# Causal attention of a two-layer decoder: another order of the instructions on all five engines

### What is the reference?

```python
# end of layer 0: each token takes its 4 expert rows, weighted, plus the residual
# layer 1, first sublayer (causal attention, H = 16, HD = 16, S = 64)
h = _layernorm(x)
qkv = (h @ w_qkv.T).reshape(16, 64, 3, H, HD)
q, k, v = qkv[:, :, 0], qkv[:, :, 1], qkv[:, :, 2]
scores = einsum('bthd,bshd->bhts', q, k) / sqrt(HD)
scores = where(causal, scores, -1e9)
ctx = einsum('bhts,bshd->bthd', softmax(scores), v)
x = x + ctx.reshape(16, 64, 256) @ w_o.T
```

### What was edited?

For the causal block each engine gets a list of its own. One step of the loop now reaches over four tiles: TensorE runs the product with V of tile n, the values of n+1, the queries and scores of n+2, and the transposed input and keys of n+3. Keys and queries signal apart, so that the masked keys (`k_mask`) need not wait for the queries. V is copied out of PSUM by ScalarE instead of VectorE. The gathers of a tile are issued in two halves, with the root of another tile between them, and one `product` per tile follows. The V buffer is filled by VectorE after the first statistics, the two 16-bit constants by ScalarE. The operations are the same.

```diff
 # GpSimd
-            if slots:
-                slots.fetch(pool, 1)
-            pool.memset(V2[:, :, :, :, :], 0.0).then_inc(zeroed, 1)
+            if not causal:
+                pool.memset(V2[:, :, :, :, :], 0.0).then_inc(zeroed, 1)
...
             if slots:
-
-                pool.wait_ge(zeroed, 3)
+                slots.fetch(pool, 1, 0)
                 for n in range(NT):
+                    if n + 1 < NT:
+                        slots.fetch(pool, n + 1, 1)
                     root(n)
                     if n + 2 < NT:
-                        slots.fetch(pool, n + 2)
-                        if n < 4:
-                            slots.rope.product(pool, (2, 3, 6, 7)[n])
-                for i in (0, 1, 4, 5):
-                    slots.rope.product(pool, i)
+                        slots.fetch(pool, n + 2, 0)
+                    slots.rope.product(pool, (2, 3, 6, 7, 0, 1, 4, 5)[n])
 # ScalarE
+            if causal:
+                act.activation(ident16[:, :], ident[:, :], ACT.Copy)
+                act.activation(cmask16[:, :, :], bcast(C["cmask"][:, :], 1, HG), ACT.Copy).then_inc(ready, 1)
+                for n in range(-3, TILES):
+                    at(n, ct_copy)
+                    at(n + 3, h_out)
+                    at(n + 1, pt_copy)
+                    at(n + 2, exps)
+                    at(n + 3, q_copy)
+                    at(n + 2, v_copy)
+                return
 # TensorE
+            def keys(n):
+                pe.wait_ge(hT_ok, n + 1)
+                if n:
+                    pe.wait_ge(k_out, n)
+                for g in range(DC):
+                    for c in range(DC):
+                        ins = pe.matmul(p_kg[:, g, :], of(n, "wk")[:, c, P * g:P * g + P], hT[:, n % 2, c, :], start=(c == 0), stop=(c == DC - 1))
+                ins.then_inc(k_ok, 1)
+
+            def queries(n):
+                if n:
+                    pe.wait_ge(q_out, n)
+                for g in range(DC):
+                    for c in range(DC):
+                        ins = pe.matmul(p_qg[:, g, :], of(n, "wq")[:, c, P * g:P * g + P], hT[:, n % 2, c, :], start=(c == 0), stop=(c == DC - 1))
+                ins.then_inc(qk_ok, 1)
...
-            pe.wait_ge(zeroed, 3)
             if causal:
                 pe.wait_ge(ready, 1)
+                for n in range(-3, TILES):
+                    at(n, pv)
+                    at(n + 2, queries)
+                    at(n + 1, values)
+                    at(n + 2, scores)
+                    at(n, turn_ctx)
+                    at(n + 3, turn)
+                    at(n + 1, turn_probs)
+                    at(n, project)
+                    at(n + 3, keys)
+                return
 # VectorE
+            if causal:
+                for n in range(-2, TILES + 2):
+                    at(n, k_mask)
+                    at(n + 1, norm_b)
+                    at(n - 2, o_norm)
+                    if n + 2 < TILES:
+                        slots.add(dve, n + 2)
+                    at(n, soft)
+                    at(n - 2, residual)
+                    at(n + 2, norm_a)
+                    if n == -2:
+                        dve.memset(V2[:, :, :, :, :], 0.0).then_inc(zeroed, 1)
+                        dve.wait_ge(zeroed, 1)
+                        for par in range(2):
+                            col = par * (HD + 1) + HD
+                            dve.memset(V2[64 * par:64 * par + 64, :, :, :, col:col + 1], 1.0).then_inc(zeroed, 1)
+                return
             dve.wait_ge(zeroed, 3)
-            if causal:
-
-                dve.tensor_copy(ident16[:, :], ident[:, :])
-                dve.tensor_copy(cmask16[:, :, :], bcast(C["cmask"][:, :], 1, HG)).then_inc(ready, 1)
 # the gather
-    def fetch(self, pool, n):
+    def fetch(self, pool, n, *halves):
+
         if n >= NROWS:
             pool.wait_ge(self.summed, K0 * (n - NROWS + 1))
-        for k in range(K0):
+        for k in [2 * half + i for half in halves or (0, 1) for i in range(2)]:
```

More of the change, by code:

```diff
@@ L175, in attention16 @@
          exp_ok, pt_ok, pt_out, o_ok, o_out, ct_ok, ct_out, proj_ok, zeroed, dve_step, max_ok,
-         dvar_ok, drstd_ok, r_step, l_step, res_ok, clip_ok, fin_ok, ready, xb_ok, hi_ok) = m.sems(
+         dvar_ok, drstd_ok, r_step, l_step, res_ok, clip_ok, fin_ok, ready, xb_ok, hi_ok, k_ok) = m.sems(
             tag, "var_ok rstd_ok hn_ok turned hT_ok qk_ok q_out k_out v_ok v_out s_ok s_out"
                  " exp_ok pt_ok pt_out o_ok o_out ct_ok ct_out proj_ok zeroed dve_step max_ok"
-                 " dvar_ok drstd_ok r_step l_step res_ok clip_ok fin_ok ready xb_ok hi_ok")
+                 " dvar_ok drstd_ok r_step l_step res_ok clip_ok fin_ok ready xb_ok hi_ok k_ok")
         if route:
@@ L186, in routed, with at @@
                 step(*more, n)
+        def at(n, step):
+            if 0 <= n < TILES:
+                step(n)
         block = m.stack.enter_context(nc.Block())
@@ L205, in _ @@
         def _(pool):
-            if slots:
-                slots.fetch(pool, 1)
-            pool.memset(V2[:, :, :, :, :], 0.0).then_inc(zeroed, 1)
[L210 to L213, removed]
+            if not causal:
+                pool.memset(V2[:, :, :, :, :], 0.0).then_inc(zeroed, 1)
+                pool.wait_ge(zeroed, 1)
+                for par in range(2):
+                    col = par * (HD + 1) + HD
+                    pool.memset(V2[64 * par:64 * par + 64, :, :, :, col:col + 1], 1.0).then_inc(zeroed, 1)
             def root(n):
@@ L317, in v_copy @@
                 act.wait_ge(v_ok, n + 1)
+                if causal and n == 0:
+                    act.wait_ge(zeroed, 3)
                 for b in range(2):
@@ L381, in turn @@
                 elif n >= 2:
-                    pe.wait_ge(v_out, n)
+                    pe.wait_ge(v_out, n - 1 if causal else n)
                 for c in range(DC):
@@ L399, in qk @@
                 ins.then_inc(qk_ok, 1)
-            def values(n):
-                if n == 0:
+            def keys(n):
[13 more added lines that the diff above has]
+                ins.then_inc(qk_ok, 1)
+            def values(n):
+                if causal:
+                    if n + 1 < TILES:
+                        pe.wait_ge(hT_ok, n + 2)
+                    else:
+                        pe.wait_ge(v_out, n)
+                elif n == 0:
                     pe.wait_ge(hT_ok, 2)
@@ L441, in turn_probs @@
                 pe.wait_ge(exp_ok, n + 1)
+                if causal and n:
+                    pe.wait_ge(pt_out, n)
                 for j in range(NP):
@@ L475, in _ @@
             wait_loaded(pe, 0)
-            pe.wait_ge(zeroed, 3)
             if causal:
                 pe.wait_ge(ready, 1)
+                for n in range(-3, TILES):
[9 more added lines that the diff above has]
+                return
+            pe.wait_ge(zeroed, 3)
             turn(0)
@@ L527, in norm_a @@
                 u = n % 2
-                if slots:
-                    slots.add(dve, n)
                 if n >= NT:
@@ L543, in k_mask @@
             def k_mask(n):
-                dve.wait_ge(qk_ok, n + 1)
+                dve.wait_ge(k_ok if causal else qk_ok, n + 1)
                 for g in range(DC):
@@ L560, in v_copy @@
                         dst_ = V2[64 * par:64 * par + 64, u, :, b, par * (HD + 1):par * (HD + 1) + HD]
-                        if causal:
[L562 to L565, removed]
+                        bias = of(n, "bv")[S * b:S * b + S, :].rearrange("p (n a d) -> p n a d", a=2, d=HD)[:, :, par, :]
+                        ins = dve.tensor_tensor(dst_, src, bias, ALU.add)
                 ins.then_inc(v_out, 1)
```

### Where does the old version spend its time?

How to read it: one execution, slowest core, us unless ns; L and a number is a source line. 1 busy time by engine, 2 the same in 40 slices (tenths; PEclk the granted TensorE clock), 3 DMA queues, 4 the chain that set the end, 5 groups by cost and what they waited for, 6 DMA issues and landing times. The chain is left out here.

```text
span 980.8 us, 15964 instructions
## 1 busy us (share of the span) xinstructions
PE 825.9 (84%) x5491; PEld 551.3 (56%) x5498; DVE 655.3 (67%) x1420; ACT 514.1 (52%) x1353; POOL 297.5 (30%) x254
## 2 busy tenths in 40 slices
PE   2898887469994287767999999997599999999997
PEld 2676665338883265633677777785334444444443
DVE  2774677749872377649989998873545555655654
ACT  1678764328764054524666666663534454455452
POOL 1111245720001644416555455430202222222220
PEclk9999997579997599969999999998589999999999
DMA  9960001228993211000000000001063344443331
GB/s 310 395 245 2 2 24 43 79 93 284 327 328 111 66 44 44 2 0 1 1 1 1 1 1 1 1 2 51 9 159 113 112 122 123 126 115 112 112 97 43
DMA packets 35402, 90.75 MB, mean 93 GB/s; under 512 B 6406, under 2 KB 8969, under 8 KB 34826
## 3 DMA queue, kind: packets, MB, share of 16 engines
q1 hardware_dynamic: 32266, 81.63, 25.7%
q0 software_dynamic: 3072, 8.30, 2.7%
HBM read 67.71 MB, written 22.29 MB: 92 GB/s over the span
## 5 line engine op out<-in xcount | busy, mean ns | idle before, releaser
L1260 POOL TENSOR_TENSOR m1ws<-m1raw,m1ws 128x768 f16<-128x768 f32 x33 | 55.0, 1668 | 219.1 <-ACT m1raw L1263 219.1
L1570 DVE TENSOR_TENSOR m1sg<-m1sg,m1Wb 128x512 f32<-128x512 f32 x66 | 61.1, 926 | 64.0 <-ACT m1sg L1488 53.1
L1492 ACT ACTIVATE m1ap<-m1ac 128x512 f16<-128x512 f32 x66 | 41.6, 630 | 116.3 <-DVE m1ac L1576 116.3
L1530 PE MATMUL m1pg<-m1hs,m1ws 128*128 128x512 f16 x396 | 97.6, 383 | 3.7 <-PEq L60 3.7
L1530 PE MATMUL m1pu<-m1hs,m1ws 128*128 128x512 f16 x396 | 97.6, 383 | 0.0
L1541 PE MATMUL m1py<-m1ap,m1ws 128*128 128x512 f16 x396 | 96.3, 379 | 1.2 <-DVE m1ap L1582 1.2
L892 POOL TENSOR_TENSOR xqr<-xqr,xt 128x512 f32<-128x512 f32 x48 | 71.1, 1489 | 35.8 <-DVE xt L1162 35.7
L1582 DVE TENSOR_TENSOR m1ap<-m1ac,m1ap 128x512 f16<-128x512 f32 x66 | 45.7, 692 | 45.9 <-ACT m1ap L1492 45.9
L1530 PEld LDWEIGHTS m1pg<-m1hs,m1ws 128*128 128x128 f16 x396 | 39.0, 99 | 51.6 <-issue 5.8
L1626 POOL DMA_INDIRECT rows<-slots_out,slot x32 | 32.7, 1021 | 114.0 <-DMA slots_out<-m0yo 101.5
L1530 PEld LDWEIGHTS m1pu<-m1hs,m1ws 128*128 128x128 f16 x396 | 39.1, 99 | 47.7 <-issue 1.6
(11 more groups left out here) (288 smaller groups left out, 1920.2 us busy)
## 6 DMA issues: line engine op xcount, KB each, us to landing
m1Wb<-wt_dram SPq DMA_DIRECT2D x66, 256.0 KB, 3.9
m1raw<-in_m_w SPq DMA_DIRECT2D x33, 384.0 KB, 4.2
slots_in<-m0h SPq DMA_DIRECT2D x1, 8192.0 KB, 25.9
m0rg<-in_m_wgu SPq DMA_DIRECT2D x16, 512.0 KB, 5.8
m0xg<-slots_in SPq DMA_DIRECT2D x32, 256.0 KB, 4.4
slots_out<-m0yo SPq DMA_DIRECT2D x32, 256.0 KB, 3.9
m0rd<-in_m_wd SPq DMA_DIRECT2D x8, 512.0 KB, 6.1
xwo<-in_x_wo SPq DMA_DIRECT2D x1, 2048.0 KB, 11.9
```

What stands on the lines that cost most here:

```text
L1260: pool.tensor_tensor(ws[:, u, 1, :], raw[:, u, :], ws[:, u, 0, :], ALU.subtract).then_inc(prep_ok, 1)
L1492: act.activation(ap[:, q, 0, :], ac[:, q, :], ACT.Copy).then_inc(ah_ok, 1)
L1530: ins = pe.matmul(bank[:, :], part(ws, u, sw, c, which), hs[:, sh, c, CH * q:CH * q + CH], start=(k == 0), stop=(k == 5))
L1570: dve.tensor_tensor(sg[:, q, :], sg[:, q, :], Wb[:, u, CH * q:CH * q + CH], ALU.mult).then_inc(sw_ok, 1)
```

### What were the times without the change?

| | us |
|---|---|
| median of three runs | 976.76 (974.58 to 977.16) |
| the profiled execution: its own time | 982.76 |
| its span in the trace | 980.8 |
| busy in the span: TensorE matmul | 825.9 (84%) |
| busy in the span: VectorE | 655.3 (67%) |
| busy in the span: ScalarE | 514.1 (52%) |
| busy in the span: GpSimd | 297.5 (30%) |

### Faster or slower?

New time over old: 0.9883, so faster.

The changed kernel takes 965.43 us (median, 962.02 to 968.12) beside 976.96 us before; the ratio is 0.9883 with a 95% interval of 0.9855 to 0.9911, so 11.5 us or 1.2% faster. Its profiled execution took 962.02 us (span 960.1 us), the profiled execution of before 982.76 us (span 980.8 us). The two traces thus differ by 20.7 us, more than the runs that were timed; the first experiment shows which part of that is not the kernel's.

A forecast was written before the change was run, and what follows sets the result against it. The whole causal block was taken to lie on the path, with TensorE's list setting its steps. Gains of 8.5 (filling), 3.5 (steps) and 0.5 (drain) sum to 12.5 us: 976.8 - 12.5 = 964.3 us, range 957 to 971.

The forecast's parts named there:

- filling: Causal block, first gather to first exponentials, 27.3 us: VectorE and the first tile's keys start earlier, 8.5 us gained.
- seven steps: Causal block, first to last exponentials, 66.3 us: each step goes from 9.5 to about 9.0 us, 3.5 us gained.
- drain: Causal block, last exponentials' start to the end, 13.7 us: only the earlier residual helps, an estimated 0.5 us gained.
- TensorE's list: Steps of the causal block: TensorE's work, about 8.2 us a tile with small gaps, sets a step of about 9.0 us.
- The longer ring through ScalarE: Causal block's steps: exponentials-to-exponentials chain and GpSimd's halves stretch a step from 9.5 to 11 us, giving 981 us; slower 0.04.
- V's copy: Steps: 1.1 us a tile moved to ScalarE, bringing VectorE and ScalarE to about 6.5 and 6.3 us.

The follow-up runs named there:

- the first experiment: The kernel before, run and traced once more with no edit: 973.68 us in one run.

### Why was the prediction right, and where its reasons were not?

The prediction was 964.3 us, from 12.5 us gained in one block, the causal attention of the second layer: 8.5 in its filling (from the first gather to the first exponentials), 3.5 in its seven steps (to the last exponentials) and 0.5 in its drain (from there to the end). The kernel took 965.4 us. The main cause is that this block, which lies on the path from end to end, shrank from 100.9 us (in a second trace of the kernel before, whose time of 973.7 us is near the timed runs) to 87.6 us: 7.9 us in the filling, 4.5 in the steps, 0.8 in the drain. Behind the block little changed (554.9 us after, 554.8 and 554.1 in the two traces of before).

- **The filling (8.5 us forecast; 8.2 against the first trace, 7.9 against the second).** Right, for the reasons given. VectorE had waited for GpSimd's fill of the V buffer, and the first tile's keys for the second tile's transpose. With only VectorE's late start put back (GpSimd fills the V buffer again, behind four gathers), the time from the first gather to the first exponentials rose from 19.2 to 24.1 us and the kernel took 969.1 us; with only the old lists of TensorE, ScalarE and VectorE put back it was 21.9 us and the kernel took 970.1 us. The two add up to 7.6 of the 7.9 us.
- **The steps (3.5 us forecast; 8.8 against the first trace, 4.5 against the second).** About right in size, but not in its terms. The steps of 9.5 us were read from one trace, of an execution of 982.8 us; a second execution had steps of 8.9 us on average, without the 1.7 us waits before the softmax's division, and of 8.4 us where nothing was held. TensorE's list, put at 8.2 us with gaps, was to hold a step at 9.0 us; the size is wrong: five of seven steps took 7.5 to 8.0 us. The mechanism holds in the trace of the kernel with all table products behind the last root. There a middle step takes 7.76 us and TensorE is busy for all of it, where it had gaps in a step of before (7.91 us of 8.39); VectorE works 6.44 and ScalarE 6.35 us, forecast at 6.5 and 6.3. The longer ring through ScalarE, which was feared to stretch a step to 11 us, did not show in these steps. No run shortened TensorE's list, so that it is the limit is read from the trace, where the ends of matmuls are modelled.
- **The first step** makes up 2.45 of the steps' 4.5 us (10.0 us before, 7.55 after) and goes with TensorE's granted clock, which the forecast left out. In all eight traces it took 7.5 to 7.6 us at 0.95 and 1.00, and 8.9 to 10.1 us at 0.67 to 0.83. No run shows the clock to be the cause.
- **What made two steps 9.2 and 9.4 us** was not forecast: VectorE's sums of gathered rows took up to 4.56 us instead of 2.04, beside a table product of GpSimd that now falls into each step. With all eight products behind the last root the sums took 2.03 to 2.07 us and the kernel 959.0 us. So the place of the products gave back 6.5 us by the medians, 3.9 us of block by the traces. The forecast could not see it: it took each duration from a trace in which sums and products never met.
- **Luck.** That the total came within 1.2 us is in part luck. Filling and steps had more to give than was forecast, as the 959.0 us show, and the unforeseen holding of VectorE took most of that back.
- **V's copy** was counted as 1.1 us of load moved between engines with room. Its place weighs more. Put back on VectorE behind the sums, it made TensorE wait 12.1 us for the PSUM buffer that holds V, and the kernel took 976.2 us, no faster than before; ahead of the sums it took 968.2 us.
- **The drain (0.5 us forecast).** Measured 0.8 us against the second trace and 3.1 against the first. The 13.7 us that the forecast started from run to the start of the last residual; to its end it was 14.1 us. The work behind the last exponentials is not the same, either: 88 matmuls of the changed kernel stand there, 52 before. The times go with TensorE's granted clock in that stretch: 0.59, 0.86 and 1.00 in the three traces. Why the changed kernel keeps the full clock to the end was not tried.
- **The gathers in halves** were not tried alone. In the changed kernel the second root still stands behind four gathers and a product, as it did before.

Not settled: why the product with V ended late in three steps of the first execution of the kernel before. The profile names a DMA as what ended the wait, by inference; the second execution shows no such wait.

### What carries over to other kernels?

In a short pipelined block look at the filling first: which engine stands idle until another has done work that it could do itself, and which first tile waits for the second. When work is moved between engines, read beside what it will now run, and which buffer its place in the list holds: the same copy cost nothing that the timed runs could tell from noise, or all of the gain, by where it stood. And before a long wait in one trace is counted as a gain, see whether that execution's own time agrees with the timed runs.

### Not expected of the hardware

VectorE's weighted sum of two SBUF operands took 0.47 to 0.51 us alone and, in the timeline of the changed kernel, four of them took 4.56 us when a GpSimd product of two SBUF operands (2.36 us) began among them; beside gathers alone four took 2.04 us. The Trainium skill, on the page "SBUF — State Buffer", in the section "Who interferes with whom", says that a VectorE instruction with two SBUF inputs contends with a GpSimd instruction that reads SBUF. The traces here agree: with the products moved away, all eight tiles' sums were back at 2.03 to 2.07 us. The sum that was held took 3.01 us: its row starts 0.35 us ahead of the product's and ends 0.3 us behind it, while the product kept its length.

The sums are not alone in this. Normalizing a tile (`TENSOR_SCALAR`, SBUF to SBUF) took 2.01 us instead of 0.40 beside a product, and the scaling of the maximum 0.94 and 0.87 instead of 0.17 to 0.19 us in the run with the old lists. Masking the keys, which reads one input from PSUM, kept its 0.68 us beside a product.
